# Rounding to fp4 with one integer addition and one mask in place of four operations

### What is the reference?

```python
_GRID = [0.0, 0.5, 1.0, 1.5, 2.0, 3.0, 4.0, 6.0]
_MID = [0.25, 0.75, 1.25, 1.75, 2.5, 3.5, 5.0]
def fp4_quant_dequant(x):                      # x in blocks of 16: xb
    scale = jnp.maximum(jnp.max(jnp.abs(xb), axis=-1, keepdims=True) / 6.0, 1e-12)
    xn = xb / scale
    idx = jnp.searchsorted(_MID, jnp.abs(xn))
    return _GRID[idx] * jnp.sign(xn) * scale
def fp4_linear(x, w):
    return jnp.einsum('bsk,nk->bsn', fp4_quant_dequant(x), fp4_quant_dequant(w))
...
    gate = fp4_linear(x, w_gate)               # w_gate, w_up: 2816 x 1024
    y = fp4_linear(x, w_up)
    h = jax.nn.silu(gate) * y
    return fp4_linear(h, w_down)               # w_down: 1024 x 2816
```

### What does the change do?

The reciprocal of the scale is now that of the scale times 2^42, and the multiplication carries another factor of 2^-84, so that the scaled values lie in float32's subnormal range, where the bits are a fixed-point number. The upper 16 bits of each value get 32 added as an integer, and a mask clears the lower six bits of the sum. The last multiplication brings in 2^84. Steps 4 to 7 become two, so a rounding has seven steps in place of nine; the temporary `m` is gone, and the places where steps are portioned out are renumbered.

```diff
-EXP_BITS = 0x7F80
-HALF_BIT = 0x0040
+KEEP_BITS = 0xFFC0
+HALF_STEP = 32
+UNIT = 2.0 ** 42
+DOWN, UP = 2.0 ** -84, 2.0 ** 84
...
         elif s == 1:
-            e.tensor_scalar(t["bm"], t["bm"], 1.0 / 6.0, 1e-12, ALU.mult,
+            e.tensor_scalar(t["bm"], t["bm"], UNIT / 6.0, 1e-12 * UNIT, ALU.mult,
                             ALU.max).then_inc(*vs.up())
         elif s == 2:
             e.reciprocal(t["rs"], t["bm"]).then_inc(*vs.up())
         elif s == 3:
-            e.tensor_tensor(grp(w, 16), grp(x, 16), rep(t["rs"], nb, 16), ALU.mult).then_inc(q_w, 1)
+            e.scalar_tensor_tensor(grp(w, 16), grp(x, 16), DOWN, rep(t["rs"], nb, 16), ALU.mult,
+                                   ALU.mult).then_inc(q_w, 1)
         elif s == 4:
             hi = w.bitcast(U16).rearrange("p (n two) -> p n two", two=2)[:, :, 1]
-            e.tensor_scalar(t["m"].bitcast(U16), hi, EXP_BITS, HALF_BIT, ALU.bitwise_and,
-                            ALU.bitwise_or).then_inc(*vs.up())
+            e.tensor_scalar(o.bitcast(U16), hi, HALF_STEP, None, ALU.add).then_inc(*vs.up())
         elif s == 5:
-            e.tensor_scalar(t["m"], t["m"], 1.5, 64.0, ALU.max, ALU.mult).then_inc(*vs.up())
-        elif s == 6:
-            e.tensor_tensor(o, w, t["m"], ALU.add).then_inc(*vs.up())
-        elif s == 7:
-            e.tensor_tensor(o, o, t["m"], ALU.subtract).then_inc(*vs.up())
+            e.tensor_scalar(o.bitcast(U16), o.bitcast(U16), KEEP_BITS, None,
+                            ALU.bitwise_and).then_inc(*vs.up())
         else:
-            e.tensor_tensor(grp(o, 16), grp(o, 16), rep(t["bm"], nb, 16), ALU.mult).then_inc(q_o, 1)
+            e.scalar_tensor_tensor(grp(o, 16), grp(o, 16), UP, rep(t["bm"], nb, 16), ALU.mult,
+                                   ALU.mult).then_inc(q_o, 1)
...
-    def side_dve(e, i, a=0, b=18):
+    def side_dve(e, i, a=0, b=14):
...
-        for s in range(9):
+        for s in range(7):
...
-                    if s == 6 and 2 <= k < 46:
+                    if s == 4 and 2 <= k < 46:
                         e.wait_ge(tr_ps, TRN["w", min(k - 2, 43)] + 1)
...
-            side_dve(e, SIDE_AT[k], 0, 9)
+            side_dve(e, SIDE_AT[k], 0, 7)
...
-                side_dve(e, SIDE_AT[k], 9, 18)
+                side_dve(e, SIDE_AT[k], 7, 14)
...
     def f_h_steps(j, si):
-        if j % 2 == 0 and 2 * NXP + j // 2 < NT:
-            return (0, 5, 9, 14, 18, 18, 18)[si:si + 2]
-        return (0, 4, 8, 11, 15, 18, 18)[si:si + 2]
+        return (0, 4, 7, 11, 14, 14, 14)[si:si + 2]
...
                 if j % 2 == 0 and si >= 4:
-                    fx_dve(e, j // 2, (0, 4)[si - 4], (4, 9)[si - 4])
+                    fx_dve(e, j // 2, (0, 4)[si - 4], (4, 7)[si - 4])
```

More of the change, by code:

```diff
@@ L299, in build @@
     side_x, side_o = m(4 * I_FFN), m(2 * I_FFN)
-    side_m, side_b = m(2 * HB), m(8 * (HB // 16)).bitcast(F32)
+    side_b = m(8 * (HB // 16)).bitcast(F32)
     wg_x = [side_x[:, D * c:D * c + 2 * D].bitcast(F32) for c in (7, 9, 0, 2)]
@@ L317, in q_tmp @@
     def q_tmp(h, cols):
-        return dict(m=side_m[:, HB * h:HB * h + cols], bm=side_b[:, 88 * h:88 * h + cols // 16],
+        return dict(bm=side_b[:, 88 * h:88 * h + cols // 16],
                     rs=side_b[:, 176 + 88 * h:176 + 88 * h + cols // 16])
@@ L326, in build @@
     f_q = [f_hq[:, 0:HB], f_hq[:, HB:I_FFN]]
-    f_t = [dict(m=m(HB), bm=m(2 * (HB // 16)).bitcast(F32), rs=m(2 * (HB // 16)).bitcast(F32))
+    f_t = [dict(bm=m(2 * (HB // 16)).bitcast(F32), rs=m(2 * (HB // 16)).bitcast(F32))
            for h in range(2)]
@@ L334, in build @@
     fx_x, fx_q, fx_T = m(2 * D).bitcast(F32), m(D), m(D)
-    fx_t = dict(m=f_t[0]["m"][:, 0:D], bm=f_t[0]["bm"][:, 0:D // 16], rs=f_t[0]["rs"][:, 0:D // 16])
+    fx_t = dict(bm=f_t[0]["bm"][:, 0:D // 16], rs=f_t[0]["rs"][:, 0:D // 16])
     m = Take(mem)
@@ L510, in side_dve @@
                         e.wait_ge(w4_in[k % 4], 16 * (k // 4 + 1))
-                    if s == 6 and 2 <= k < 46:
+                    if s == 4 and 2 <= k < 46:
                         e.wait_ge(tr_ps, TRN["w", min(k - 2, 43)] + 1)
-                    if s == 6 and k == 44:
+                    if s == 4 and k == 44:
                         e.wait_ge(tr_ps, TRN["w", 43] + 1)
-                    if s == 6 and k == 45:
+                    if s == 4 and k == 45:
                         e.wait_ge(w4_st[1], slot(43))
-                    if s == 6 and k >= 46:
+                    if s == 4 and k >= 46:
                         e.wait_ge(d_tr, 3 * (k - 45))
@@ L913, in p0_dve @@
             else:
-                side_dve(e, SIDE_AT[k], 9, 18)
+                side_dve(e, SIDE_AT[k], 7, 14)
             q_hat_dve(e, j)
             if k == NP:
-                side_dve(e, SIDE_AT[k], 9, 12)
+                side_dve(e, SIDE_AT[k], 7, 9)
                 q_hat_dve(e, j + 1)
@@ L1136, in sm_dve @@
     def sm_dve(e):
-        side_dve(e, 24, 12, 15)
+        side_dve(e, 24, 9, 11)
         sm_max_dve(e, 1)
-        side_dve(e, 24, 15, 18)
-        side_dve(e, 25, 0, 9)
+        side_dve(e, 24, 11, 14)
+        side_dve(e, 25, 0, 7)
         sm_sum_dve(e, 1)
         sm_mul_dve(e, 1)
-        side_dve(e, 25, 9, 18)
+        side_dve(e, 25, 7, 14)
         for i in range(26, 30):
@@ L1285, in a_dve @@
             x = A_PAIRS[p]
-            for s in range(9 if x < NXP else 0):
+            for s in range(7 if x < NXP else 0):
                 for h in range(2):
-                    if s == 6 and x >= 1:
+                    if s == 4 and x >= 1:
                         e.wait_ge(a_tr, 2 * x - 1 + h)
@@ L1548, in fx_dve @@
                 e.wait_ge(fx_n, i + 1)
-            if s == 6 and i >= 1:
+            if s == 4 and i >= 1:
                 e.wait_ge(ft_ps, FTN["x", t - 1, 0] + 1)
@@ L1618, in f_dve @@
                             e.wait_ge(y_ev, NSUB * j)
-                        if s == 6 and j >= 2:
+                        if s == 4 and j >= 2:
                             e.wait_ge(ft_ps, FTN["h", j - 2, 2] + 1)
```

### What did one profiled run look like?

The page is one execution under the profiler, slowest core; times in us unless marked ns, Lnnn a source line. Parts: engine busy times, 40 slices in busy tenths (PEclk is TensorE's granted clock), DMA queues, the critical chain, the costliest instruction groups (busy, mean ns, idle before and its releaser), DMA issues.

```text
span 3074.8 us, 46643 instructions; the slowest of 8 cores (3044.3 to 3074.8 us)
## 1 busy us (share of the span) xinstructions
PE 2671.5 (87%) x13873; PEld 1196.7 (39%) x14022; DVE 2220.3 (72%) x3347; ACT 1794.7 (58%) x2430; POOL 309.2 (10%) x516
## 2 busy tenths in 40 slices
PE   1367887786779999999999997899999999999987
PEld 1234434333334555555555553333333333333322
DVE  7877889897779999999999885455443446645344
ACT  5588887452222445444545454357777864667775
POOL 0000111001100000000000001122111112111100
PEclk9978778678989999999999998899999999999999
DMA  7454443337872444442323235643656455746673
GB/s 230 150 170 141 153 162 126 107 111 254 306 257 65 101 93 107 97 103 76 93 69 90 63 116 189 167 114 95 180 124 164 109 149 165 197 122 149 158 190 93
DMA packets 321237, 430.96 MB, mean 140 GB/s; under 512 B 211034, under 2 KB 221274, under 8 KB 319586
## 3 DMA queue, kind: packets, MB, share of 16 engines
q1 hardware_dynamic: 278242, 277.47, 33.2%
q0 software_dynamic: 42752, 150.50, 15.3%
HBM read 292.11 MB, written 152.57 MB: 145 GB/s over the span
## 4 chain that ended last, share of the span: by engine, by line
PE 70%; issue 11%; DVE 7%; ACT 6%; DMA 4%; SPq 1%; DVEq 0%; ACTq 0%; POOL 0%; POOLq 0%
PE ps_s L1462 9%; PE ps_o L1444 9%; PE ps_u L1437 9%; PE ps_o L1897 7%; PE ps_u L1715 6%; PE ps_u L1730 5%; PE ps_s L1878 5%; PE ps_u L974 3%; PE ps_u L1995 3%; PE ps_o L974 3%; PE ps_s L553 3%; PE ps_s L1225 2%; PE ps_u L1115 2%; ACT mem L1912 2%; PE ps_u L1721 1%
## 5 line engine op out<-in xcount | busy, mean ns | idle before, releaser
L1912 ACT ACTIVATE mem<-ps_s,front_small 128x1024 bf16<-128x1024 f32 (+3 forms) x640 | 590.4, 989 | 221.5 <-PE ps_s L1878 217.4
L1897 PE MATMUL ps_o<-mem 128*128 128x512 bf16 (+3 forms) x1236 | 336.1, 351 | 23.2 <-DVE mem L1919 13.0
L1444 PE MATMUL ps_o<-mem 128*128 128x512 bf16 (+1 forms) x1536 | 338.7, 364 | 8.9 <-DVE mem L1612 8.9
L1437 PE MATMUL ps_u<-mem 128*128 128x512 bf16 (+1 forms) x1536 | 337.0, 362 | 1.9 <-DVE mem L1283 1.9
L1462 PE MATMUL ps_s<-mem 128*128 128x512 bf16 x1408 | 336.6, 380 | 0.8 <-ACT mem L1478 0.8
L553 PE MATMUL ps_s<-identb_sb,mem 128*128 128x128 bf16 x1888 | 158.6, 238 | 171.4 <-ACT mem L580 78.0
L1730 PE MATMUL ps_u<-mem 128*128 128x512 bf16 x998 | 236.0, 387 | 22.3 <-ACT mem L1778 9.2
L1715 PE MATMUL ps_u<-mem 128*128 128x512 bf16 x1024 | 241.8, 381 | 8.4 <-DVE mem L1742 8.2
L1878 PE MATMUL ps_s<-mem 64*128 64x512 bf16 (+3 forms) x1280 | 229.5, 353 | 14.3 <-ACT mem L1912 3.8
L450 DVE TENSOR_TENSOR mem<-mem 128x1024 bf16<-128x1024 f32 (+1 forms) x156 | 216.6, 1425 | 31.8 <-PE ps_s L553 30.0
L1568 ACT ACTIVATE mem<-ps_u 128x512 f32<-128x512 f32 x192 | 107.3, 559 | 225.2 <-PE ps_u L1437 210.0
(11 more groups left out here) (179 smaller groups left out, 3911.4 us busy)
## 6 DMA issues: line engine op xcount, KB each, us to landing
mem<-x_in SPq DMA_DIRECT2D x32, 1024.0 KB, 9.6
mem<-x_in SPq DMA_DIRECT2D x46, 512.0 KB, 6.2
s_tm<-mem POOLq DMA_DIRECT2D x32, 512.0 KB, 11.6
mem<-s_tm SPq DMA_DIRECT2D x32, 512.0 KB, 7.7
x<-mem POOLq DMA_DIRECT2D x32, 512.0 KB, 9.6
g<-mem POOLq DMA_DIRECT2D x32, 512.0 KB, 3.8
mem<-x SPq DMA_DIRECT2D x32, 512.0 KB, 6.1
mem<-g SPq DMA_DIRECT2D x32, 512.0 KB, 7.1
```

The costliest lines, as they stand in the source:

```text
L1437: mm = e.matmul(grp(pb[n % 2][:, 0:nw], 128), xT[:, 128 * ec:128 * ec + 128], gu_cols(w_g, ec, si), start=(ec == 0), stop=(ec == EC - 1))
L1444: mm = e.matmul(grp(pb[2 + n % 2][:, 0:nw], 128), xT[:, 128 * ec:128 * ec + 128], gu_cols(w_u, ec, si), start=(ec == 0), stop=(ec == EC - 1))
L1897: mm = e.matmul(ps_o[h][:, 512 - w:512], vt[:, c0:c0 + 128], PT[t % 3][:, 512 * h:512 * h + w], start=first, stop=last)
L1912: e.activation(grp(PT[t % 3], 512)[:, :, 0:w], grp(ps_s[t % 2], 512)[:, :, 0:w], AF.Exp, bias=b_sh[:, 8 * C + p:8 * C + p + 1], scale=0.12 ...
```

### How long did it take before?

| engine | busy us | share of the span | instructions |
|---|---|---|---|
| PE (matmul) | 2671.5 | 87% | 13873 |
| DVE | 2220.3 | 72% | 3347 |
| ACT | 1794.7 | 58% | 2430 |
| POOL | 309.2 | 10% | 516 |

### What was predicted before the run?

PE was taken to bound the feed-forward stage, VectorE, ACT and PE together 160 to 470 us, VectorE alone 470 to 590. Savings of 20, 23, 8 and 9 us sum to 60: 3082 - 60 = 3022 us, between 2985 and 3058.

### Did it help?

The kernel now needs 2.4% less time.

The kernel takes 2993.11 us (median) against 3076.24 us before; the ratio is 0.9761, 95% interval 0.9735 to 0.9787. Each kernel had one slow run among its four (3406.76 us before; 3352.09 us after, with the cores of one die at a granted clock near 0.81), and the ratio and its interval are formed without slow runs. The profiled execution took 2992.52 us. Its slowest core is core 7, that of the kernel before was core 0. The mean over the eight cores went from 3057.3 to 2983.2 us, 74 us less.

What follows compares the result with a forecast made beforehand.

Steps and rivals of the forecast that it cites:

- the start: Weight preparation ahead of the projections: perhaps 8 us saved.
- the projections: 160 to 470 us: 1.5 of 3.8 us per pair, some 20 us over 13 steps; 470 to 590 us: about 23.
- the attention-sum stage: Normalized-sum stage: 18 narrow chunks, 34 us of VectorE time; mostly moves data, next to nothing gained.
- the feed-forward stage: Some 193 us of VectorE time under a full PE buys nothing; the rest, mostly this stage's start, 9 us.
- The prices: Rounding passes on 1024-wide chunks: addition 687 ns, mask 423, three-operand multiplications the same as plain ones.
- The saving in VectorE's time: All rounding: 1910 ns per 1024-wide chunk, about 2600 per 1408-wide one, about 350 us of VectorE time.
- The way to the other side: Rounding's 16-bit passes at 1222 ns, slower multiplications, reordered waits stalling PE in feed-forward: 3095 us; slower by over 2% 0.03.

### Why the prediction came out right on the whole, and where its terms were wrong

The forecast was 3022 us, 60 us (1.9%) less, and faster by over 2% was nearly as likely in it as a change within 2%. The kernel took 2993.11 us, ratio 0.9761 (0.9735 to 0.9787), some 73 us less and inside the forecast range of 2985 to 3058. The main cause is VectorE's shorter rounding at the places where PE or the next stage waited for it: the start (16 us), the projections, half of it in their last four steps (18 us), the attention-sum stage (19 us) and the first three tiles of the feed-forward stage (14 us, of which 6 are a higher granted clock), as means over the cores. With the new rounding in the weights alone the time falls by 1.3%, in the attention-sum stage alone by 0.4%, in the feed-forward stage alone by 0.3%. That the total came so close is partly luck: two large errors had opposite signs, 25 us too much for the projections and 19 too little for the attention-sum stage.

**The prices were right.** The integer addition on strided 16-bit halves was forecast at 687 ns and took 689; the mask was forecast at 423 and took 422; the three-operand multiplications cost what the two-operand ones did. The Trainium skill ("VectorE: DVE Perf Modes", the perf-mode tier table) puts one-source operations on dense 16-bit data in SBUF at four elements per cycle and two-source ones on such data at two; the trace agrees for the mask (422 ns for 1024 elements) and for the old subtraction (688 ns). The old addition mixed float32 and bf16 and took 1222 ns: that one pass was most of what the change removed. One thing in the account of the change is put too simply: only scaled values below 1 are subnormal. Those from 1 to 6 have the three lowest normal exponents, whose bits follow on from the subnormal ones, and with one mantissa bit kept the steps there are 0.5, 1 and 2, as in the fp4 grid.

**The saving in VectorE's time was 8% smaller than the sum of durations.** The durations of the passes before and after give 76 x 1.91 + 80 x 2.51 = 346 us; busy time fell by 318 us. Neighbouring instructions overlap: two 1024-wide passes of 1.22 us stand as 2.35 us in the timeline. For a pair of chunks the removed part is 5.35 us before (717.09 to 722.44 in the timeline further down) and 1.88 after (705.89 to 707.77): 3.5 us saved, not 3.8.

**The feed-forward stage was judged rightly.** The prediction gave nothing for 187 us less of VectorE time under a full PE. With only that stage changed, the time behind its third tile stayed (947.4 and 948.1 us), and its first three tiles gave 9 us. In the whole change they gave 13.6, where the forecast had 9 for them and all the rest. Of these, 5.7 are PE's own busy time, which fell from 70.6 to 64.9 us for the same products while the granted clock rose from 0.915 to 0.98. The two levels are 1.2 and 2.4 GHz, and the rise means more time at the higher one. PE had been busy 141 of 199 us in the stage just ahead before the change and 137 of 180 after, and it sat idle 9 us in these tiles before and 1 after; no run separates the two. The forecast had no term for the clock. In the projections and the attention-sum stage PE's busy time fell as well (324.6 to 317.8 us and 140.7 to 136.5), at a clock of 0.82 and 0.86 before and 0.84 and 0.90 after; no run tells how much of that shortened these stages, and it can be at most 7 and 4 us of their 18 and 19.

**The projections gave 18 us and not 43.** A step is a pair of tiles, sixteen in all. The prediction let 1.5 of 3.8 us per step through for 13 steps (20 us) and took 23 us more from the last ones. Steps 1 to 11 took 278.2 us before and 277.3 after on core 7, and 279.9 and 276.2 on the mean of the cores: next to nothing came through. It had seen three engines at 74 to 88% and divided the gain between them, but ACT set the step. Over these eleven steps on core 7 ACT was busy 245.3 us in both kernels, VectorE 244.9 before and 207.2 after. Before the change the two were equally busy, so their shares could not tell which of them set the step. The freed time turned into waits of VectorE for others:

```profile
DVE mem L448 <- PE ps_s L553: 37.1, 15, 3.9
DVE front_small L830 <- ACT mem L816: 35.3, 11, 6.1
```

These are VectorE's two largest waits from 134 to 520 us on core 7 in the kernel after (total, times, longest); before, the second was 19.2 us, and the wait for the transposes 6.7. Two further kernels show it. With the addition and the mask left out for the weights, another 1.1 us less of VectorE work per chunk, steps 1 to 11 stayed at 276.0 us on core 7. With the two sums that ACT forms for each tile taken over 256 of 1024 columns, 2.5 us less of ACT work per step, they took 253.1 us, and the stage went from 421.9 to 393.4. Only in the last four steps, where ACT has less to do, did VectorE's gain arrive: 104.0 to 96.6 us on core 7, 9 us on the mean. There too ACT now counts: less ACT work took 5 us more from them, less VectorE work 2.

**The attention-sum stage gave 19 us, and the prediction had next to nothing.** It said that the stage "mostly moves data". The step that failed is reading a stage by its highest busy share. PE writes each tile's sum into one of two buffers, and the VectorE instruction that empties a buffer (line 1283) stands behind the rounding in VectorE's order. PE's own order puts the transposes of the rounded chunks behind those two sums, and its largest wait in the stage on core 7 is for the rounding's last step (total, times, longest), before and after:

```profile
PE ps_u L553 <- DVE mem L454: 45.8, 9, 6.9
```

```profile
PE ps_u L553 <- DVE mem L453: 20.9, 16, 3.3
```

VectorE's timeline on core 7 before:

```profile
710.32 1.22 DVE L1283 SCALAR_TENSOR_TENSOR mem<-mem,ps_s 128x1024 f32<-128x1024 f32 x1 [2.23 <-PE ps_s L1225]
711.46 2.34 DVE L434 TENSOR_REDUCE mem<-mem 128x64 f32<-128x1024 f32 x2
...
717.09 1.29 DVE L445 TENSOR_SCALAR mem<-mem 128x1024 uint16<-128x1024 uint16 x2
718.30 0.75 DVE L448 TENSOR_SCALAR mem<-mem 128x1024 bf16<-128x1024 bf16 x2
718.97 2.35 DVE L450 TENSOR_TENSOR mem<-mem 128x1024 bf16<-128x1024 f32 x2
721.24 1.28 DVE L452 TENSOR_TENSOR mem<-mem 128x1024 bf16<-128x1024 bf16 x2
722.44 2.35 DVE L454 TENSOR_TENSOR mem<-mem 128x1024 bf16<-128x1024 bf16 x2
724.71 2.34 DVE L1283 SCALAR_TENSOR_TENSOR mem<-mem,ps_s 128x1024 f32<-128x1024 f32 x2
731.32 1.22 DVE L1283 SCALAR_TENSOR_TENSOR mem<-mem,ps_s 128x1024 f32<-128x1024 f32 x1 [4.27 <-PE ps_s L1225]
734.77 1.22 DVE L1283 SCALAR_TENSOR_TENSOR mem<-mem,ps_s 128x1024 f32<-128x1024 f32 x1 [2.23 <-PE ps_s L1225]
```

and after:

```profile
699.12 1.22 DVE L1283 SCALAR_TENSOR_TENSOR mem<-mem,ps_s 128x1024 f32<-128x1024 f32 x1 [2.23 <-PE ps_s L1225]
700.26 2.34 DVE L436 TENSOR_REDUCE mem<-mem 128x64 f32<-128x1024 f32 x2
...
705.89 1.29 DVE L448 TENSOR_SCALAR mem<-mem 128x1024 uint16<-128x1024 uint16 x2
707.10 0.76 DVE L450 TENSOR_SCALAR mem<-mem 128x1024 uint16<-128x1024 uint16 x2
707.77 2.35 DVE L453 SCALAR_TENSOR_TENSOR mem<-mem 128x1024 bf16<-128x1024 bf16 x2
710.04 2.35 DVE L1283 SCALAR_TENSOR_TENSOR mem<-mem,ps_s 128x1024 f32<-128x1024 f32 x2
718.70 1.22 DVE L1283 SCALAR_TENSOR_TENSOR mem<-mem,ps_s 128x1024 f32<-128x1024 f32 x1 [6.31 <-PE ps_s L1225]
```

Behind the rounding two sums stand ready at once (x2, no wait), so both buffers were full and PE stood at the transposes; after that VectorE waits for PE (4.27 and 2.23 us). The two take turns, and the rounding is a link of the chain, although VectorE is busy only 157 of 202 us there and PE 140 (before). The rounding's part, from the first sum to the next pair's, fell from 13.3 us (711.46 to 724.71) to 9.8, and the period of four tiles from 24.1 to 21.8 us. With only this stage's rounding changed the period was 22.2 us and PE's wait for rounded chunks 10.9 us; with only the weights' changed the period stayed at 23.9 and that wait at 47.3. The stage still gave 7 us there, because VectorE came to it on time: it took the first sum 13.1 us after PE's first product before the change, and 3.7 us after it in that kernel. About 1.2 us of each 3.5 did not arrive. PE's wait for the stored activations (xnT) grew from 6.9 to 14.8 us in the stage, ACT's for the input from 17.1 to 35.6, and the DMA engines' busy share from 0.79 to 0.89: data movement looks like the next limit, as the prediction had it for the first, but no run tests it.

**The start gave 16 us and not 8.** PE there waited for rounded weights and for ACT, which waited for a factor that VectorE computes behind the second side: ACT's wait for it (line 685) was 14.7 us before and 6.4 after on core 7, PE's for the rounded chunks 41.4 and 30.1. With the new rounding in the weights alone the start gave 14 us.

**The way to the other side did not come.** The prediction's strongest case against itself had the 16-bit passes as slow as the old mixed-type addition (1222 ns) and PE stalled by reordered waits; the passes took 689 and 422 ns, and PE is full in the feed-forward stage (400 of 400 us).

### What carries over to other kernels?

Where several engines are about equally busy, ask which of them will keep its share when another gets faster: here ACT and VectorE both read 88% over eleven steps, ACT stayed there, and 15% less of VectorE's busy time (244.9 to 207.2 us) bought next to nothing. Where two engines hand few buffers to and fro, what stands between two of the handovers in the engine's order is on the path, however idle both engines look; a pair of evacuations without a wait behind a long job is the mark of it. A large cut of one engine's work is worth the places where others queue behind it, mostly stage boundaries, and must be summed from those and not from busy time.

### What did the hardware show that was not expected?

A pass that waits for the one just before it on the same data costs more than its duration: the 1408-wide mask lasts 0.52 us, takes 0.44 us of the engine's time in turn with another chunk's, and 0.63 us in a row with waits. The Trainium skill ("VectorE: DVE Perf Modes", the section on the DRAIN) reports for eight copies that a semaphore behind each costs nothing extra. In this chain of masks, each waiting for the one before on the same data, a pass cost 0.19 us more than in turn with another chunk's, and the measurement decides here. Two interleaved chunks thus hide a cost that one chunk alone would show: with six masks per chunk in a row the kernel took 4.6% longer than before the change, though the sum of durations had put it level.
